# Expert weights loaded in parts, and the query rows of every attention unit loaded from ScalarE's DMA queue

**Profile.** How to read it: one execution, slowest core, us unless ns; L and a number is a source line. 1 busy time by engine, 2 the same in 40 slices (tenths; PEclk the granted TensorE clock), 3 DMA queues, 4 the chain that set the end, 5 groups by cost and what they waited for, 6 DMA issues and landing times. The chain is left out here.

```text
span 1359.6 us, 25527 instructions
## 1 busy us (share of the span) xinstructions
PE 1226.2 (90%) x8636; PEld 742.5 (55%) x8645; DVE 907.1 (67%) x2363; ACT 693.2 (51%) x1528; POOL 328.2 (24%) x443
## 2 busy tenths in 40 slices
PE   6778798899989998998969999999988999998898
PEld 2235344557656664675524444565555667665566
DVE  7995667666667787646548674233868988965544
ACT  4443476664344446673445434534655465456453
POOL 4554022001111111011212312122154444411001
PEclk9988999899989999998979999999998999999999
DMA  7006223011332122021652210311010000131121
GB/s 215 1 12 212 85 72 95 25 64 58 90 125 65 48 97 69 33 71 40 189 205 65 74 49 9 109 45 51 7 46 1 1 1 16 55 115 56 56 68 43
DMA packets 75789, 93.06 MB, mean 68 GB/s; under 512 B 6536, under 2 KB 60272, under 8 KB 73840
## 3 DMA queue, kind: packets, MB, share of 16 engines
q1 hardware_dynamic: 74640, 89.34, 20.6%
q0 software_dynamic: 1024, 2.10, 0.5%
HBM read 64.25 MB, written 28.67 MB: 68 GB/s over the span
## 5 line engine op out<-in xcount | busy, mean ns | idle before, releaser
L1461 ACT ACTIVATE P<-bank 128x512 f32<-128x512 f32 (+1 forms) x448 | 226.4, 597 | 104.0 <-PE bank L1157 103.3
L1873 DVE TENSOR_REDUCE mx<-bank 128x2 f32<-128x512 f32 x320 | 195.3, 681 | 79.1 <-PE bank L1128 78.9
L1042 PE MATMUL bank<-identb 128*128 128x512 bf16 x619 | 173.3, 393 | 3.0 <-DVE res L1803 1.5
L1674 POOL TENSOR_SCALAR rstd<-mv 128x2 f32<-128x2 f32 x56 | 15.3, 273 | 527.6 <-DVE mv L1725 435.0
L1170 PE MATMUL bank<-P,V 128*32 128x256 f32 (+1 forms) x1536 | 98.3, 375 | 7.6 <-ACT P L1461 7.1
L2021 DVE TENSOR_TENSOR room<-room 128x512 f32<-128x512 f32 x96 | 62.2, 699 | 58.8 <-DMA room<-gate_rows 32.4
L1128 PE MATMUL bank<-QKR 48*128 48x256 bf16 (+1 forms) x896 | 81.4, 275 | 16.4 <-DMA QKR<-split_rows 6.4
L1042 PEld LDWEIGHTS bank<-identb 128*128 128x128 bf16 x619 | 50.5, 99 | 81.3 <-issue 42.0
L1268 PE MATMUL bank<-xT,room 128*128 128x256 f32 x384 | 93.4, 393 | 0.0
L1274 PE MATMUL bank<-room 128*128 128x256 f32 x384 | 91.8, 386 | 0.7 <-DVE room L2021 0.7
L1157 PE MATMUL bank<-QKR 50*128 50x256 bf16 (+1 forms) x896 | 80.1, 274 | 7.3 <-ACT P L1461 3.3
(11 more groups left out here) (288 smaller groups left out, 2437.9 us busy)
## 6 DMA issues: line engine op xcount, KB each, us to landing
QKR<-split_rows SPq DMA_DIRECT2D x112, 192.0 KB
room<-gate_rows SPq DMA_DIRECT2D x48, 256.0 KB, 3.8
split_rows<-parts SPq DMA_DIRECT2D x56, 192.0 KB, 2.3
split_rows<-parts SPq DMA_DIRECT2D x56, 128.0 KB, 2.0
room<-in_w SPq DMA_DIRECT2D x6, 1024.0 KB, 8.8
room<-in_w SPq DMA_DIRECT2D x3, 2048.0 KB, 18.3
split_rows<-parts SPq DMA_DIRECT2D x56, 64.0 KB, 1.7
room<-in_mask SPq DMA_DIRECT2D x4, 512.0 KB, 5.7
```

Of the source, the lines that this page charges most:

```text
L1042: nc.tensor.matmul(bk[:, :], identb[:, :], identb[:, :].unsqueeze(1).to_broadcast([128, 4, 128]), start=True, stop=True, skip_group_check= ...
L1461: nc.scalar.activation(P[:, (e - 1) % NBUF_P, 0:width], psum(st, p)[:, 0:width], ACT.Exp, scale=SCALE).then_inc(read[k], 1)
L1873: V_.reduce_max(to, sc[:, :].rearrange("p (t s) -> p t s", t=TPB), AX.X).then_inc(read[k], 1)
```

**Timings so far.**

- median of 3 runs: 1355.61 us (1353.09 to 1360.19)
- profiled execution: 1361.56 us, span 1359.6 us
- granted TensorE clock, mean: 0.970
- PE busy: 1226.2 us (90%), of it the filler's line L1042 173.3 us
- DVE, ACT, POOL busy: 907.1 (67%), 693.2 (51%), 328.2 us (24%)
- DMA: 93.06 MB, 68 GB/s over the span

**Computes.**

```python
x = ln(x + mamba(x))                                  # L0: selective scan, 16 states
x = ln(x + cross_attention(x, ctx))                   # attention 0, 16 heads of 8
x = ln(x + gqa_then_capacity_moe(x))                  # attention 1, expert layer 0
x = ln(x + wide_self_attention(x))                    # attention 2: softmax(x x^T) x, then 2048x128
x = ln(x + cross_attention(x, ctx))                   # attention 3
x = ln(x + dense_moe(x))                              # expert layer 1, 8 experts, top 2
x = ln(x + causal_attention(x))                       # attention 4
x = ln(x + masked_cross_attention(x, ctx, adj, mask)) # attention 5
x = ln(x + swiglu_top2_moe(x))                        # expert layer 2 ("dispatched")
x = ln(x + linear_attention(x))                       # feature maps, causal cumulative sums
x = ln(x + gathered_cross_attention(x, ctx))          # attention 6
x = ln(x + relu_moe(x))                               # expert layer 3
```

**Patch.**

**Query rows from ACT's queue.** ROWS keeps the two DMAs for the keys on SP. A new step ROWQ issues the two for the queries from ACT's queue, with the same waits: the unit's six stores landed, and the last P2 of unit n-3 done. The semaphore that SM waits for still counts four DMAs.

**Weights in parts.** The load of layer 1's weights becomes two steps and that of layer 2's three. In the planner, the first part needs SHIFT of an earlier unit as well: for layer 1 that of (2, 1), for layer 2 that of (5, 1); the second part needs that of (2, 2), or (5, 2), and the third that of (5, 3). The zeros need SHIFT of (3, 0). The load of layer 3 is as it was.

**The planner's numbers.** SP's steps get longer durations (RH 0.9 to 1.25, RL 1.8 to 2.5, SHIFT 1.3 to 1.4, GL 0.35 to 0.47, LD 0.1 to 1.0 us), ROWS is halved and ROWQ put at 1.5 us on ACT. Large DMAs are booked on a common account of 400 KB per us, and a DMA lands no sooner than 2 us after that account has reached it. The PSUM banks that the expert layers' first matmuls may hold fall from 5 to 3, those of PV from 4 to 3. The table `FAVOUR` has other values. With these the order of all engines comes out new.

```diff
@@ -58,23 +58,27 @@
-    "QK": ((PE, 0.86), (ACT, 1.7)), "RH": ((SP, 0.9),), "SPLIT": ((POOL, 0.75), (ACT, 0.75), (POOL, 2.0)), "RL": ((SP, 1.8),), "ROWS": ((SP, 2.8),),
+    "QK": ((PE, 0.86), (ACT, 1.7)), "RH": ((SP, 1.25),), "SPLIT": ((POOL, 0.75), (ACT, 0.75), (POOL, 2.0)), "RL": ((SP, 2.5),), "ROWS": ((SP, 1.55),), "ROWQ": ((ACT, 1.5),),
-    "BIAS": ((DVE, 1.15),), "SM": ((PE, 0.24), (DVE, 1.25)), "MS": ((DVE, 0.36),), "MT": ((PE, 0.15), (ACT, 0.3)), "SHIFT": ((SP, 1.3),),
+    "BIAS": ((DVE, 1.15),), "SM": ((PE, 0.24), (DVE, 1.27)), "MS": ((DVE, 0.36),), "MT": ((PE, 0.15), (ACT, 0.3)), "SHIFT": ((SP, 1.4),),
-    "LC": ((PE, 1.1), (ACT, 0.35)), "LW": ((SP, 0.1),), "LD": ((SP, 0.1),),
+    "LC": ((PE, 1.1), (ACT, 0.35)), "LW": ((SP, 0.1),), "LD": ((SP, 1.0),),
-LANDING = {"SC": 2.2, "BL": 2.5, "YS": 2.2, "YG": 2.2, "RL": 2.1, "ROWS": 4.2, "SHIFT": 3.2, "GB": 2.2, "GL": 2.5, "LD": 14.0, "LW": 4.0}
+LANDING = {"SC": 2.2, "BL": 2.5, "YS": 2.2, "YG": 2.2, "RL": 2.1, "ROWS": 4.2, "ROWQ": 4.2, "SHIFT": 3.2, "GB": 2.2, "GL": 2.5, "LD": 2.5, "LW": 4.0}
+KB_PER_US = 400.0
+KB = {"RH": 256, "RL": 512, "ROWS": 384, "ROWQ": 384, "SHIFT": 8, "GB": 8, "GL": 256, "BL": 192, "YS": 192, "LW": 1024,
+      ("LD", "w"): 2048, ("LD", "part"): 2048, ("LD", "wide"): 1024, ("LD", "mask"): 1536, ("LD", "mask2"): 512, ("LD", "mask3"): 512, ("LD", "lin"): 2048,
+      ("LD", "select"): 576, ("LD", "ctx"): 128, ("LD", "zero"): 1920}
...
@@ -157,6 +161,7 @@
+    out.append([("ROWQ", a, b) for a, b in units])
@@ -197,7 +202,7 @@
-    out += [[("LD", "zero")], [("LD", "w", 1), ("LD", "w", 2), ("LD", "lin"), ("LD", "select"), ("LD", "w", 3)], [("LD", "wide")], [("LD", "mask"), ("LD", "mask2"), ("LD", "mask3")],
+    out += [[("LD", "zero")], [("LD", "part", 1, 0), ("LD", "w", 1), ("LD", "part", 2, 0), ("LD", "part", 2, 1), ("LD", "w", 2), ("LD", "lin"), ("LD", "select"), ("LD", "w", 3)], [("LD", "wide")], [("LD", "mask"), ("LD", "mask2"), ("LD", "mask3")],
@@ -335,12 +340,12 @@
-        if k == "ROWS":
+        if k in ("ROWS", "ROWQ"):
-            return ([("ROWS", a, b)] + ([("MS", *back, 1)] if back else []) + ([("BIAS", b, 0)] if a == MASKED else [])) if r[2] == 0 else []
+            return ([("ROWS", a, b), ("ROWQ", a, b)] + ([("MS", *back, 1)] if back else []) + ([("BIAS", b, 0)] if a == MASKED else [])) if r[2] == 0 else []
@@ -430,9 +435,14 @@
             m = r[1]
             if m == 3:
                 return [("LT", 1, B - 1, 1, 1, 1), ("LA", B - 1, NH - 1)]
-            return [("MO", m - 1, B - 1, *expert_units(m - 1)[-1])] + ([("ZV", B - 1, NH - 1)] if m == 2 else [])
+            return [("LD", "part", m, m - 1), ("SHIFT", *((SELF_WIDE, 2) if m == 1 else (MASKED, B - 1)), 1)]
+        if r[0] == "part":
+            m, i = r[1:]
+            if i:
+                return [("LD", "part", m, i - 1), ("SHIFT", MASKED, 2, 1)]
+            return [("MO", m - 1, B - 1, *expert_units(m - 1)[-1]), ("SHIFT", *((SELF_WIDE, 1) if m == 1 else (MASKED, 1)), 1)] + ([("ZV", B - 1, NH - 1)] if m == 2 else [])
         if r[0] == "zero":
-            return [("LC", 1, 1, 1)]
+            return [("LC", 1, 1, 1), ("SHIFT", 3, 0, 1)]
         if r[0] == "select":
             return [("DO", 1, NBLOCK - 1)]
         if r[0] == "wide":
@@ -449,20 +459,22 @@
-MOST = {"score": 4, "prob": 4, "up": 5, "mamba": 6, "out": 4, "feat": 2, "turn": 3, "mix": 4}
+MOST = {"score": 4, "prob": 4, "up": 3, "mamba": 6, "out": 3, "feat": 2, "turn": 3, "mix": 4}
...
@@ -582,6 +600,9 @@
+        if kbytes(st):
+            moved = max(moved, t - cost(st)[-1][1]) + kbytes(st) / KB_PER_US
+            done[st] = max(done[st], moved + 2.0)
@@ -911,10 +932,9 @@
                             sp.wait_ge(filled["LT"], 2 * NEARLY)
                     else:
                         sp.wait_ge(consts, 2)
-                    for q in range(2):
-                        for p in range(2):
-                            sp.dma_start(QKR[64 * p:64 * p + ROWS_K, n % NROWS, q, :, :],
-                                         scratch[n % 2, q, :, 64 * p:64 * p + 64, :].rearrange("r (d h) t -> r d h t", d=DH)).then_inc(rows_in[n % NROWS], 16)
+                    for p in range(2):
+                        sp.dma_start(QKR[64 * p:64 * p + ROWS_K, n % NROWS, 1, :, :],
+                                     scratch[n % 2, 1, :, 64 * p:64 * p + 64, :].rearrange("r (d h) t -> r d h t", d=DH)).then_inc(rows_in[n % NROWS], 16)
                 elif st[0] == "SHIFT":
                     _, a, b, h = st
                     n = unit[(a, b)]
@@ -967,15 +987,18 @@
                         full(sp, ("LA", B - 1, NH - 1))
                         sp.wait_ge(filled["LT"], count[("LT", 1, B - 1, TPB - 1, 1, 1)])
                         full(sp, ("LO", B - 1, 7))
+                        load(w1s[m], f"w1_{m}", experts_in)
+                    load(w2s[m], f"w2_{m}", experts_in)
+                elif st[:2] == ("LD", "part"):
+                    m = st[2]
+                    if st[3]:
+                        load(w3, "w3_2", experts_in)
                     else:
                         full(sp, ("MO", m - 1, B - 1, *last_unit(m - 1)))
-                    if m == DISPATCHED:
-                        full(sp, ("ZV", B - 1, NH - 1))
-                        sp.wait_ge(norm_done, max(count[("NORM", SUB_OF[("moe", 0)], b)] for b in range(B)))
-                    load(w1s[m], f"w1_{m}", experts_in)
-                    if m == 2:
-                        load(w3, "w3_2", experts_in)
-                    load(w2s[m], f"w2_{m}", experts_in)
+                        if m == DISPATCHED:
+                            full(sp, ("ZV", B - 1, NH - 1))
+                            sp.wait_ge(norm_done, max(count[("NORM", SUB_OF[("moe", 0)], b)] for b in range(B)))
+                        load(w1s[m], f"w1_{m}", experts_in)
                 elif st == ("LD", "mask"):
                     full(sp, ("ZV", B - 1, NH - 1))
                     load(adj, "adj", side_in)
@@ -1449,6 +1472,18 @@
                     if n >= 2:
                         act.wait_ge(shift_in[(n - 2) % NROWS][h], 32 * ((n - 2) // NROWS + 1))
                     nc.scalar.copy(msT[:, n % 2, h, :], bk[0:NH, 0:S]).then_inc(read[k], 1)
+                elif k == "ROWQ":
+                    n = unit[st[1:]]
+                    act.wait_ge(rows_stored_to[n % 2], 96 * (n // 2 + 1))
+                    if n >= NROWS:
+                        full(act, last_scores(n - NROWS))
+                        if st[1] == GATHERED:
+                            act.wait_ge(filled["LT"], 2 * NEARLY)
+                    else:
+                        act.wait_ge(consts, 2)
+                    for p in range(2):
+                        nc.scalar.dma_start(QKR[64 * p:64 * p + ROWS_K, n % NROWS, 0, :, :],
+                                            scratch[n % 2, 0, :, 64 * p:64 * p + 64, :].rearrange("r (d h) t -> r d h t", d=DH)).then_inc(rows_in[n % NROWS], 16)
                 elif k == "P2":
                     if st == ("P2", GATHERED, 0, 0):
                         full(act, ("LM", B - 1, 3))

```

More of the change, by code:

```diff
@@ L324, in needs @@
         return [("GT", b), ("LD", "ctx", b)] + ([("QK", GATHERED, b - 1), ("V", GATHERED, b - 1)] if b else [])
-    if k in ("MT", "SHIFT", "QK", "SPLIT", "RH", "RL", "ROWS", "V", "SM", "MS", "P2", "PV", "OT", "OX", "Y"):
+    if k in ("MT", "SHIFT", "QK", "SPLIT", "RH", "RL", "ROWS", "ROWQ", "V", "SM", "MS", "P2", "PV", "OT", "OX", "Y"):
         a, b = r[:2]
@@ new lines @@
+FAVOUR = {"P2": 0.4, "PV": 0.3, "SM": 0.2, "MH": 0.9, "MG": 0.8, "MO": -0.3, "MB": 1.2, "MC": 2.5, "LF": 0.3, "LR": 2.6, "BIAS": 2.2, "GS": 0.6,
+          "MY": 0.5, "DT": 0.9, "MS": -1.0, "LY": 0.0, "LV": 0.4, "LN": -1.6, "GL": 0.2, "XG": 0.2, "RANK": 0.8, "OT": 1.1, "GB": -1.9, "Z": -0.4,
+          "GQ": -0.1, "GM": 0.9, "RH": -1.1, "GT": 0.4, "ZV": -0.2, "NORM": 1.3, "SPLIT": -0.1, "STAT2": 1.8, "RL": 3.5, "YT": 0.7, "ME": 3.5, "MN": 2.8,
+          "YTc": 1.2, "GATEa": 1.2, "MTa": 1.5, "MHd": -0.7, "SHIFTc": 2.1, "YCc": 3.7, "QK": 0.6, "MOa": -1.4, "YTd": 0.2, "YTb": -0.3, "SHIFTd": 3.8, "MTd": 1.5,
+          "ROWSc": -1.1, "YCb": -0.1, "MTc": 1.4, "MTb": 1.6, "YCd": 3.3, "SPLITd": 1.1, "OXc": -1.4, "BIb": 0.1, "Ya": 0.3, "YCa": 3.7, "ROWSd": -0.9, "GLd": 0.9,
+          "BId": 1.1, "MCa": 1.6, "GBd": 0.9, "MCb": 1.2, "DL": 3.1, "XGc": 1.4, "LK": 1.2, "GBb": 1.0, "XB": -1.3, "GATEd": 0.9, "XBa": 0.6, "MEa": 0.4,
+          "Yd": 1.2, "SPLITa": 1.6, "HGa": 2.1, "MA": 1.0, "GBc": -1.3, "GATEc": -0.5, "SHIFTb": -0.4, "RLb": 0.6, "NORMc": 1.3, "GBa": -0.3, "BIc": 2.6, "SPLITb": 3.5,
+          "BIa": 3.1, "STAT2a": 1.7, "STATa": 1.0, "MEb": 3.4, "MHc": 2.0, "MAa": -0.4, "QKb": 0.8, "Va": -1.1, "RHa": 3.4, "NORMb": 0.6, "HGb": -0.2, "GLc": 3.9,
+          "DH": 2.5, "SCc": 0.2, "DHc": 3.1, "EIDc": 0.1, "XBc": -1.7, "SLOTc": 0.6, "RHb": 2.0, "GLb": 1.8, "ROWSb": 1.9, "RANKa": 0.2, "YGc": 0.7, "MXa": 1.8,
```

(10 more changed lines are left out.)

16 lines of the change are left out of this document (2 added, 14 removed).

**Estimate beforehand.** PE was taken as the spine, its span set by waits, mainly behind bulk loads. Terms -11 - 7 - 4 + 2 - 3 + 5.6 + 2 + 2 = -13.4 us gave 1348.2 from the profiled 1361.56, so a median of 1342, range 1324 to 1364.

**Outcome.** Change in run time: -1.5%.

The changed kernel takes **1334.97 us** (median of 4 runs, 1333.34 to 1336.82) against 1355.47 us for the kernel before, beside which it ran: a ratio of 0.9845, 95% interval 0.9815 to 0.9875, 20.5 us faster. The forecast was 1342, within 1324 to 1364. A second measurement, on another chip, gave 0.9855 (0.9819 to 0.9890). So the sign and the range were right and the size was not: 13.6 us were forecast.

The account below looks back on a forecast made before the run.

Parts of the forecast that it names:

- Layer 2's weights, -11: Moving them to the end of attention 5 removes PE's 10.4 us SHIFT wait and half clock: -11 us, bounds 6.8 to 12.2.
- Layer 1's weights, -7: Two parts behind SHIFTs of attention 2 remove the 3.6 us row wait at 375 and low clock: -7 us, at most 8.2.
- The zeros, -4 and +2: Moved from attention 0 to attention 3: 4 us come back, at most 4.4; 2 us paid at the new place, at most 6.8.
- The second queue, -3 + 5.6 + 2 = +4.6: Query rows on ACT: -3 for SP's freed issues, +5.6 for ACT's issues, +2 for ROWQ waiting on stores.
- SP gives up 56 issues: Rows out 1.46 us sooner per unit, felt at two of PE's four row waits: 3 us gained, bounds 0 and 41.
- ACT's cost, 5.6 and 2: 56 issues add 41 us on ACT, 14% felt: 5.6 us; ROWQ waiting there for stores to land: 2 us, at most 32.9.
- The new order, +2: 26 more fillers in the planned order cost 2 us; other reordering nothing, with 7.3 us to either side.
- two issuers that delay each other: Rival: ACT's and SP's row issues hold each other up, ACT has 82 us more, 1348 us; chance 0.08.
- stalls that move: Rival: bulk-load stalls return in attention 2, 3 and 5, half to all of 22 us, 1353 to 1364; chance 0.17.
- ACT's pace: Rival: in attention 0 to 6 ROWQ holds the exponentials and all 41 us are felt, 1377 us; chance 0.14.
- rows as the pace: Rival: 1.46 us comes off each of 24 units, 35 us instead of 3, 1310 us (half: 1326); chance 0.16.
- no PE wait over 4 us for QKR<-split_rows: Sign that the forecast is right: no wait of PE's matmuls for row loads is longer than 4 us.

Follow-up runs that it names:

- experiment 1: Kernel before, its own order, only the bulk loads (layer 1's, layer 2's weights, zeros) at the change's places, row loads all on SP: 1337.30 us, 0.9896.
- experiment 8: Kernel before, old order, with ROWQ on ACT and the loads moved, except layer 1's weights left in place: 1332.50 us, 0.9855.
- experiments 1 and 6: experiment 1, and the kernel before with only layer 2's weights moved in parts to the end of attention 5: 1341.97 us, 0.9926.
- experiment 10: As experiment 7, but ACT issues all four row loads of a unit: 1347.98 us, 0.9968 of the kernel before.
- experiment 7: Kernel before in its old order, with both the moved loads and ROWQ on ACT put in by hand: 1333.48 us, 0.9863.
- experiment 11: Changed kernel, with gate-row loads at two places held or moved behind the row loads: 1328.11 us, 0.9806 of the kernel before.
- experiment 3: Kernel before, its order and loads, only unit (2,1)'s query rows issued by ACT: 1345.59 us, 0.9945.

**Why the prediction was right or wrong.**

- **Layer 2's weights, -11: right.** 10 us alone (0.9926); 12.0 in the trace of experiment 1, with the half clock. The 28 us of cover at the dispatched layer held.
- **Layer 1's weights, -7: too large.** 4.5 us in the trace of experiment 1, nothing that can be told beside ROWQ (experiment 8). The step that failed is that I wrote each term down as if the other parts were not there.
- **The zeros, -4 and +2: right as a mechanism.** 3.8 came back in the trace of experiment 1, nothing was paid at the new place. They were not moved alone: by the ratios of experiments 1 and 6, 14 and 10 us, 4 us are left for them and layer 1's weights together, where the trace has 8, within the noise of both. In the changed kernel the gain does not show: its lead there is -2.8, for its new order has a wait for POOL of 3.2 us at 107 and a granted clock of 0.50 from 120 to 130.
- **The second queue, -3 + 5.6 + 2 = +4.6: wrong in sign.** It measured -6.5 alone, about -4.5 beside the loads (0.9863 / 0.9896, within the noise of both), -8 to -10 in the new order. The term that failed is "SP gives up 56 issues": 2 x 1.46 us, priced as issue time, with two of the four waits left out as "counted above". One of those two was the wait at 375, and 1.48 us there undo 3 us of wait and the half clock. The two that were kept could not have given 3 us, for they hold 1.8 together. Nor is it so that each unit's rows are out 1.46 us sooner: in 11 of 28 they are out later (experiment 10), because ACT comes to them late. Neither upper bound was reached: the rows were not the pace of the units (one unit gives all).
- **ACT's cost, 5.6 and 2: not refuted, not shown.** The waits for P fell. Doubling ACT's issues costs 14 us, but mostly through late rows.
- **The new order, +2: nothing to tell** (experiment 7), within its 7.3 us. It brought its own new waits beside gate rows, some 6 us by experiment 11, not clear of the noise; what it gains elsewhere to make up for them I did not trace.
- **The execution.** The trace of before, on which every term rests, held 10 to 15 us of waits of unknown origin. I scaled by its 5.95 us over the median, and none of the terms came from that stretch, so it did no harm; it would have misled any reading of the leads.

Of the rivals, two issuers that delay each other fell by the 23 issues that overlap and, but for one, take no longer; stalls that move by experiment 1 (the loads alone leave 4.1 us of waits for rows); ACT's pace by the waits for P; rows as the pace by experiment 3. Of the signs named ahead, "no PE wait over 4 us for QKR<-split_rows" was missed by the 4.2 us at 343. The clock was 1.00 in all three stretches that were named (138 to 145, 375 to 390, 683 to 697), but 0.50 at new places, 120 to 130 and 347 to 353. That the sum came as near as 7 us is in part luck: the gain of the loads was put 6 us too high and the second queue 9 us too dear, and the two errors stand against each other. The range took in the result by its lower end, which is the end that "the bounds of the second queue" had set.

By the ratios the sum reads: loads -14, ROWQ beside them -4.5, new order about -2, together -20.5. Each of these parts has some 3 to 5 us of noise to either side, so the last two are sizes that fit and not sizes shown.

**What to carry to other kernels.**

Look for small loads that something waits for, followed at once by a bulk load on any queue: either delay the bulk until they have landed or get them out a microsecond sooner, and count the two remedies once. The price of such a place is the wait plus the clock behind it, so an issue's duration can be worth several times itself at one place and next to nothing over 27 others. A second issuer is sooner only where it is free when the load becomes ready. Before sizing a term by the difference of two profiles, compare a stretch that the change does not touch.
